# Rebuilding the fill between an edge stage and a memory stage: one scatter for the carry, gates in two passes, set-up moved earlier, index copied in halves, ring released by half heads

**Trace summary.** How to read it: one execution, slowest core, us unless ns; L and a number is a source line. 1 busy time by engine, 2 the same in 40 slices (tenths; PEclk the granted TensorE clock), 3 DMA queues, 4 the chain that set the end, 5 groups by cost and what they waited for, 6 DMA issues and landing times.

```text
span 14968.6 us, 232582 instructions
## 1 busy us (share of the span) xinstructions
PE 9545.5 (64%) x66479; PEld 8378.3 (56%) x66479; DVE 8865.5 (59%) x30656; ACT 5649.0 (38%) x15157; POOL 10474.6 (70%) x10645
## 2 busy tenths in 40 slices
PE   1456630000577777777777777777777777777775
PEld 0355530000466666666666666666666666666665
DVE  9777753332565566665666655666556666566662
ACT  0133310000244444444444444444444444444442
POOL 0377777776277777777777777777777777777777
PEclk9866655555688888888888888888888888888887
DMA  4000002221133333333333333333333333333333
GB/s 196 7 6 6 6 13 22 22 23 18 51 103 102 103 104 102 103 103 102 106 103 103 102 103 105 104 102 103 103 103 105 102 103 103 102 105 104 103 102 97
DMA packets 586586, 1256.97 MB, mean 84 GB/s; under 512 B 208263, under 2 KB 310154, under 8 KB 576524
## 3 DMA queue, kind: packets, MB, share of 16 engines
q0 software_dynamic: 468992, 1091.11, 27.0%
q1 hardware_dynamic: 106844, 139.09, 2.7%
q10 hardware_dynamic: 9648, 13.01, 0.3%
HBM read 1154.47 MB, written 88.03 MB: 83 GB/s over the span
## 4 chain that ended last, share of the span: by engine, by line
POOL 21%; PE 21%; issue 14%; DVE 13%; DMA 3%; ACT 2%; DVEq 0%; POOLq 0%; PEldq 0%; ACTq 0%
POOL ring L1417 21%; PE kT_ps L1576 6%; PE v_ps L1577 5%; DMA ring<-in_memory,index 3%; PE wide L1557 2%; PE wide L1441 1%; DVE pair_sum L1986 1%; DVE pair_sum L1982 1%; DVE found L1988 1%; PE wide L1450 1%; DVE vals_i L1947 1%; DVE z L1802 1%; PE wide L1467 1%; DVE rest L1946 1%; ACT std L1626 1%
## 5 line engine op out<-in xcount | busy, mean ns | idle before, releaser
L1417 POOL DMA_INDIRECT ring<-in_memory,index x8192 | 8100.5, 989 | 2695.7 <-issue 2470.2
L1576 PE MATMUL kT_ps<-diag,ring 128*128 128x128 f32 x16384 | 3719.4, 314 | 1115.5 <-DMA ring<-in_memory,index 1026.3
L1576 PEld LDWEIGHTS kT_ps<-diag,ring 128*128 128x128 f32 x16384 | 2996.3, 228 | 1214.2 <-issue 1054.6
L1577 PE MATMUL v_ps<-ring,diag 128*128 128x128 f32 x16384 | 3648.2, 310 | 0.0
L1577 PEld LDWEIGHTS v_ps<-ring,diag 128*128 128x128 f32 x16384 | 2967.7, 226 | 0.0
L770 POOL DMA_INDIRECT sorted_src<-moved,place x1120 | 1164.1, 1039 | 924.2 <-DVE place L682 592.0
L1752 ACT ACTIVATE diag<-ident,mem_w 128x128 f32<-128x128 f32 x4096 | 1244.5, 386 | 0.2 <-issue 0.2
L851 POOL DMA_INDIRECT rows<-node_table,index x1056 | 999.4, 946 | 341.5 <-issue 334.5
L1814 DVE SCALAR_TENSOR_TENSOR x<-wide,w_exp,x 128x128 f32<-128x128 f32 x512 | 179.2, 350 | 1695.0 <-PE wide L1433 1694.9
L913 PE MATMUL ends_ps<-ident,ends 128*32 128x128 f32 x3 | 0.8, 412 | 1408.2 <-DVEq L1029 1408.2
L913 PEld LDWEIGHTS ends_ps<-ident,ends 128*32 128x32 f32 x3 | 0.3, 122 | 1408.4 <-DVEq L1029 1408.3
(11 more groups left out here) (486 smaller groups left out, 20831.6 us busy)
## 6 DMA issues: line engine op xcount, KB each, us to landing
ring<-in_memory,index POOLq DMA_INDIRECT x8192
running<-zero_row SPq DMA_DIRECT2D x48, 1024.0 KB
routed<-in_route_wr SPq DMA_DIRECT2D x128, 257.0 KB
sorted_src<-moved,place POOLq DMA_INDIRECT x1120, 2.1
rows<-node_table,index POOLq DMA_INDIRECT x1056, 2.9
segment_first<-zero_row SPq DMA_DIRECT2D x16, 1024.0 KB
running<-state ACTq DMA_DIRECT2D x66, 192.0 KB, 2.1
adjT<-in_adjT SPq DMA_DIRECT2D x128, 64.0 KB
```

The source lines that it names most:

```text
L1417: pool.indirect_dma_start(out=ring[:, (h % 2) * TOP + k, :], out_offset=None, in_=io["memory"], in_offset=bass.IndirectOffsetOnAxis(ap=ind ...
L1576: pe.matmul(kT_ps[:, 0:D], row[:, 0:D], d, start=(k == 0), stop=(k == TOP - 1))
L1577: last = pe.matmul(v_ps[:, 0:D], d, row[:, D:2 * D], start=(k == 0), stop=(k == TOP - 1))
```

**Timings so far.**

| | before |
|---|---|
| median of the runs | 14962.2 us |
| the profiled execution, its own time | 14970.35 us |
| its span in the trace | 14968.6 us |
| PE busy | 9545.5 us (64%) |
| VectorE (DVE) busy | 8865.5 us (59%) |
| ScalarE (ACT) busy | 5649.0 us (38%) |
| GpSimd (POOL) busy | 10474.6 us (70%) |
| of it the ring gathers of line 1417, 8192 of them | 8100.5 us, mean 989 ns |
| idle before these gathers | 2695.7 us, of it "issue" 2470.2 us |

**Reference program.**

```python
# layer 0, ffn: graph attention over 524288 edges gives every one of 8192 nodes its expert gates
e = leaky_relu(a_src[src] + a_dst[dst], 0.2)
ee = exp(e - segment_max(e, dst)[dst])
alpha = ee / (segment_sum(ee, dst)[dst] + 1e-16)          # self loops included
agg = segment_sum(h[src] * alpha[:, :, None], dst) + b_gat
scores = layernorm(agg).reshape(M, 4, 4).mean(1)
w = softmax(top_k(scores, 2))                              # gates of 4 experts

# layer 3, ffn: product-key memory; per token and head 16 of 16384 rows are fetched
scores, idx = top_k(einsum(q, pk_keys), 16)                # two halves
final_scores, final_indices = top_k(scores0[..., :, None] + scores1[..., None, :], 16)
w = softmax(final_scores)
# k = sum_j w_j * keys_table[index_j], v = sum_j w_j * values_table[index_j]; causal attention per head; @ Wo
```

**Change tried.** The carry's rows are scattered to their nodes by one indirect DMA into a zeroed table `carried_nodes`, which is read back by one plain load, in place of 64 gathers. 20 of the 64 gathers of `running` are issued at the end of the edge stage and 44 at the start of `later_layers`. `node_gates` is gone: its arithmetic is `gate_columns`, run for node column 0 within the first layer of batch 0, and for the other 63 columns in pieces in hops 15 to 35 of batch 0; its tiles lie in the memory of the ring and the diagonals. The weight loads, the folded key matmuls and the constants are issued in earlier stages. In the steady state VectorE copies the index, in two halves; GpSimd waits for `diag_used` before each half head; the first eight diagonals of a head are written by eight `tensor_scalar` operations in place of one `tensor_tensor`.

```diff
 # edge_softmax, GpSimd, after the last turn
+            for h in range(EARLY_STATES):
+                gather_state(pool, m, h)
+            pool.wait_ge(carried_ready, 2)
+            pool.nop(nofuse=True)
+            pool.indirect_dma_start(
+                out=m["carried_nodes"], out_offset=bass.IndirectOffsetOnAxis(ap=m["carried_place"][:, 0:1], axis=0),
+                in_=m["carried_row"][:, :], in_offset=None, bounds_check=NODES - 1, oob_is_err=False)\
+                .then_inc(m["carried_scattered"], 16)
...
 # edge_softmax, SyncE, before the turns
+            for name, tile in list(L.items()) + [("wqT", wqT), ("keysT", keysT), ("route", route)]:
+                sp.dma_start(tile[tuple([slice(None)] * len(tile.shape))], io[name]).then_inc(s_weights, 16)
...
 # edge_softmax, TensorE, before the turns
+            pe.wait_ge(s_weights, 16 * (len(L) + 3))
+            for j in range(16):
+                last = pe.matmul(fold_ps[j // 4][:, (j % 4) * KEYS:(j % 4 + 1) * KEYS], wqT[:, j, :], keysT[:, j, :],
+                                 start=True, stop=True)
+            last.then_inc(s_folded, 1)
...
 # node_gates, removed
-            for h in range(HI):
-                pool.indirect_dma_start(
-                    out=state[:, h, :], out_offset=None, in_=m["running"],
-                    in_offset=bass.IndirectOffsetOnAxis(ap=last_place[:, h:h + 1], axis=0)).then_inc(s_rows, 16)
-                pool.indirect_dma_start(
-                    out=carried[:, h, :], out_offset=None, in_=m["carried_in"],
-                    in_offset=bass.IndirectOffsetOnAxis(ap=last_part[:, h:h + 1], axis=0)).then_inc(s_carried, 16)
...
 # later_layers
+        gate_passes = (slice(0, GATED_FIRST), slice(GATED_FIRST, HI))
+        GATE_HOP, GATE_MARKS = 15, (5, 11, 17)
...
+                if extra and hop >= GATE_HOP:
+                    extra(hop - GATE_HOP)
...
 # later_layers, SyncE
+            sp.wait_ge(m["carried_scattered"], 16)
+            sp.dma_start(gate_carried, m["carried_nodes"].rearrange("(p n) c -> p n c", p=P))\
+                .then_inc(S["carried_in"], 16)
...
 # later_layers, GpSimd
+            for h in range(EARLY_STATES, HI):
+                gather_state(pool, m, h)
+
             def body(b, front, choice, back):
+                if isinstance(b, int) and b == 2:
+                    pool.wait_ge(S["gated"], 2)
+                    pool.nop(nofuse=True)
                 if back:
-                    wait(pool, S["chosen"], b - 1)
-                    for j in range(4):
-                        wait(pool, rows_in[j], 16 * TOP * 2 * (b - 2))
-                    pool.nop(nofuse=True)
-                    pool.tensor_copy(index[:, :], index_next[:, :]).then_inc(S["index_copied"], 1)
-                    wait(pool, S["index_copied"], b - 1)
-                    pool.nop(nofuse=True)
                     for h in range(HEADS):
                         n = HEADS * (b - 2) + h
-                        wait(pool, S["rows_used"], n - 1)
-                        pool.nop(nofuse=True)
+                        if h % 4 == 0:
+                            wait(pool, S["index_copied"], 2 * (b - 2) + h // 4 + 1)
+                            pool.nop(nofuse=True)
                         for k in range(TOP):
+                            if k % HALF == 0:
+                                wait(pool, S["diag_used"], 2 * (n - 2) + k // HALF + 1)
+                                pool.nop(nofuse=True)
                             pool.indirect_dma_start(
...
 # later_layers, VectorE
+            def copy_index(batch, half):
+
+                for j in range(4):
+                    wait(dve, rows_in[j], 16 * TOP * (2 * batch - 1 + half))
+                cols = slice(half * 4 * TOP, (half + 1) * 4 * TOP)
+                plain()
+                dve.tensor_copy(index[:, cols], index_next[:, cols]).then_inc(S["index_copied"], 1)
...
                 if part == 4:
                     if j == 0:
-                        wait(dve, S["index_copied"], batch)
+                        wait(dve, S["index_copied"], 2 * batch)
...
                     if j == 3:
                         dve.sem_inc(S["chosen"], 1)
+                        copy_index(batch, 0)
...
             def weights_on_diagonals(n, h):
 
                 wait(dve, S["diag_used"], 2 * n - 1)
-                w = mem_w[:, h * TOP:h * TOP + HALF]
-                dve.tensor_tensor(diag[:, 0, :].rearrange("p (k t) -> p k t", k=HALF),
-                                  ident[:, :].unsqueeze(1).to_broadcast([P, HALF, P]),
-                                  w.unsqueeze(2).to_broadcast([P, HALF, P]), ALU.mult).then_inc(S["diag_ready"], 1)
+                for k in range(HALF):
+                    last = dve.tensor_scalar(diag[:, 0, k * P:(k + 1) * P], ident[:, :],
+                                             mem_w[:, h * TOP + k:h * TOP + k + 1], None, ALU.mult)
+                last.then_inc(S["diag_ready"], 1)
...
                 if has_choice:
+                    copy_index(b - 1, 1)
```

More of the change, by code:

```diff
@@ L169, in build, with lasting @@
             sort_edges(nc, io, locals())
-        edge_softmax(nc, io, locals())
-        node_gates(nc, io, locals())
-        later_layers(nc, io, locals())
+        later = ExitStack()
+        with later:
+            def lasting(name):
+                return later.enter_context(nc.semaphore(fresh(name)))
+            L = {n: sb(n, shape, F32, later) for n, shape in WEIGHTS.items()}
+            edge_w, eps1_ident = sb("edge_w", [P, MHA_HEADS * P], F32, later), sb("eps1_ident", [P, P], F32, later)
+            w_sim = sb("w_sim", [P, 4, 4 * KEYS], F32, later)
+            routed_expert = sb("routed_expert", [P, B], I32, later)
+            eps_ln = sb("eps_ln", [P, 1], F32, later)
+            ring = sb("ring", [P, RING, 2 * D], F32, later)
+            diag = sb("diag", [P, 2, HALF * P], F32, later)
+            some, crossing = sb("has_edges", [P, HI], F32, later), sb("crossing", [P, HI], F32, later)
+            own_score = sb("own_score", [P, HI, 4], F32, later)
+            last_place = sb("last_place", [P, HI], I32, later)
+            carried_row, carried_place = sb("carried_row", [P, NCH], F32, later), sb("carried_place", [P, 1], I32, later)
+            ring_words = ring[:, :, :].rearrange("p r c -> p (r c)")
+            node_state = ring_words[:, 0:HI * NCH].rearrange("p (n c) -> p n c", c=NCH)
+            first_state, other_states, carried_scattered = (
+                lasting(n) for n in ("first_state", "other_states", "carried_scattered"))
+            edge_softmax(nc, io, locals())
+            later_layers(nc, io, locals())
 def one_hots(dve, m, g, buf):
@@ L237, in _ @@
                                pattern=[[1, P]], channel_multiplier=-1).then_inc(consts, 1)
+            causal, head_mask = m["causal"], m["head_mask"]
+            pool.memset(causal[:, :], 0.0).then_inc(later_consts, 1)
+            for tile, pattern, first, per_part in (
+                    (m["count16"], [[1, TOP]], 0, 0), (m["head_base"], [[KEYS * KEYS, HEADS], [0, TOP]], 0, 0),
+                    (m["rank"], [[-1, 4]], 4, 0), (m["node_id"], [[1, HI]], 1, HI), (m["part_id"], [[0, 1]], 1, 1)):
+                pool.iota(tile[:, :], pattern, base=first, channel_multiplier=per_part,
+                          allow_small_or_imprecise_dtypes=True).then_inc(later_consts, 1)
+            pool.affine_select(out=head_mask[:, :], in_=ones[:, 0:MHA_HEADS], compare_op=ALU.is_ge, fill=0.0,
+                               base=0, pattern=[[-16, MHA_HEADS]], channel_multiplier=1).then_inc(later_consts, 1)
+            pool.wait_ge(later_consts, 7)
+            pool.affine_select(out=causal[:, :], in_=causal[:, :], compare_op=ALU.is_ge, fill=-BIG, base=0,
+                               pattern=[[-1, P]], channel_multiplier=1).then_inc(later_consts, 1)
+            pool.affine_select(out=head_mask[:, :], in_=head_mask[:, :], compare_op=ALU.is_ge, fill=0.0,
+                               base=15, pattern=[[16, MHA_HEADS]], channel_multiplier=-1).then_inc(later_consts, 1)
+            pool.wait_ge(later_consts, 9)
         @block.sync
@@ L855, in _ @@
             more_turns(pool, used, TURNS, turn)
+            for q in range(2):
+                pool.wait_ge(stored[q], 16 * (used + 1))
+                pool.nop(nofuse=True)
+            pool.wait_ge(places_ready, 1)
+            pool.nop(nofuse=True)
[7 more added lines that the diff above has]
+                .then_inc(m["carried_scattered"], 16)
         @block.sync
@@ new lines, in _ @@
+            own.link(dve.tensor_tensor(m["carried_place"][:, :], target_ps[:, H:H + 1], settled[:, :], ALU.add))
+            has, crossing, own_score = m["some"], m["crossing"], m["own_score"]
+            own.link(dve.tensor_scalar(last_edge[:, :], end[:, :], -1.0, 0.0, ALU.add, ALU.max))
+            partition_of(dve, own, m, last_part[:, :], last_edge[:, :])
```

(152 more changed lines are left out.)

321 lines of the change are left out of this document (91 added, 230 removed).

**Outcome.** New time over old: 0.9568, so faster.

The kernel took 14315.46 us (median of four runs, 14303.78 to 14317.13) where the kernel before took 14960.9 us: a ratio of 0.9568, 95% interval 0.9551 to 0.9584. The forecast was 14,380 us. In the profiled execution the span fell from 14968.6 to 14302.0 us.

What follows compares the result with a forecast made beforehand. GpSimd's row gathers were taken to set the memory stage's pace. From 14,962 us, 400 (of 600) came off there and 180 net in the fill: 14,382 us, predicted as 14,380, range 14,220 to 14,570.

Steps and rivals of the forecast that it cites:

- GpSimd sets the pace before the change: Memory stage: GpSimd issued about 1,500 operations over 2,000 us, nearly all row gathers, with waits of only 32.9 and 22.3 us.
- The short diagonal operations free 200 us of gathers: Memory stage: eight short operations let gathers in between; 512 long ones with mean stretch near 0.4 us cost 200 us.
- 320 us of waits and 80 us for the copy will go: Memory stage, GpSimd: slot and landed-row waits about 5 us a batch, index copy with its wait 1 to 1.5 us.
- TensorE and the chain will give back part; I take 400 of 600: Memory stage: TensorE and the VectorE-ScalarE-TensorE chain return part of the 600 us gain; 400 us taken.
- rival for the slow side: Diagonals: eight take up to 2.24 us against 1.23; VectorE's chain paces every head, 15,300 us; slower given 0.02.
- The fill, 180 us: Carry to first layer falls from 250 to about 30 us; less VectorE work in batch 0 and set-up, net 180 us.
- about 30 had been left standing: Fill, carry to first layer: a scatter, one load and a one-column gate pass remain, about 30 us.
- 20 had been taken: Batch 0: the second gate pass adds some 40 us of VectorE work, half of it on the path.
- The 20 us for the set-up in the edge stage: Edge stage: the set-up was to cost 20 us there.

**Why the prediction was right in its sum and wrong in its parts.**

The change made the kernel 645 us faster: some 205 us in the fill and 440 us in the memory stage (the kernel with the rebuilt fill alone took 14,756 us, the kernel after 14,315). The forecast was 180 and 400.

**The main cause** is that in the memory stage GpSimd and TensorE stop each other far less. GpSimd fetches the rows of a head with 16 gathers into a ring that holds two heads, and TensorE uses them up. TensorE's waits for rows fell from 1026 us to 128 us. Three parts of the change do this, and they don't add up. The condition for all is that GpSimd may refill a part of the ring when half a head is used up and not a whole one: with that alone put back the kernel took 14,779 us, 464 more, no better than with all three put back (14,756). On top of it, the index copy taken off GpSimd and the short diagonal operations bring another 262 us together (14,578 without both, 14,315 with both), but 229 and 164 us when one of them is added alone.

**GpSimd sets the pace before the change: right only in part.** The prediction read it off GpSimd's waits, which were short beside its gathers. GpSimd's own work, 8192 gathers at 0.989 us, an issue gap of 0.302 us at each and some 186 us of stops for the index, adds up to 10,760 of the memory stage's 10,961 us. But work taken off GpSimd came off the time only in part or not at all. With the eight short diagonal operations alone in the kernel before, the gathers took 220 us less and the kernel 103 us less. With the index copy moved as well, the fill rebuilt and the refill still by whole heads, the two parts brought nothing: 10,963 us of memory stage without them, 10,988 with them. Under whole-head refill the two engines set the pace by turns. GpSimd plainly sets it once the refill goes by half heads: with the index copy and the long diagonal operation put back, 8192 gathers at 0.984 us with their gaps are 10,535 us, its stops for the index about 190 us more, against 10,774 measured.

**The short diagonal operations free 200 us of gathers: right in size, but hardly on the path.** The gathers' busy time fell by 208 us in the kernel after. What the gathers that began during a diagonal operation lost fell from 197 to 19 us; most of the rest, 28 us, came from gathers that met other VectorE operations (tensor_tensor on `pair_sum`) less often. With this part alone in the kernel before the gathers' time fell by 220 us, but the time by 103 us, since GpSimd then waited 93 us more for slots. Put back alone in the finished kernel, the long operation costs 34 us.

**320 us of waits and 80 us for the copy will go: wrong as a list.** The prediction priced each wait of GpSimd as time to be taken away. (Its rows give 307 us and not 320: 55.2 us over 11.5 batches, for 64.) The waits at the index copy did go, 129.1 + 57.8 us and 18.4 us of copies, less the gap of 0.3 us that stays at each. The waits for slots did not: beyond the gap they were 168 - 57 = 110 us before and are 213 - 125 = 88 us after. They are the difference between two sides that run at nearly one pace, and much of what GpSimd gains elsewhere turns into such a wait. The step that was sized worst is the refill by half heads. In the list it was worth its slot waits, 32.9 us over 11.5 batches or 183 us in all. Added alone to the rebuilt fill it did bring 178 us, but with the other two parts in place it is worth 464.

**"TensorE and the chain will give back part; I take 400 of 600": near in size, and not worked out.** The 400 was a choice, so that 440 came out is in part luck. What is given back isn't a share; the other engines set a floor. With two of 16 gathers left out the kernel took 14,259 us: the other engines need about 10,461 us. The kernel after has 10,515. GpSimd's own work now adds up to 8192 times (0.963 + 0.302) us, 10,363 us. The prediction named this floor as its rival for the slow side, from the longer VectorE work of the diagonals, and priced it at 15,300 us with 2.24 us a head. Eight took 1.70 us a head where the one operation had taken 1.23, and VectorE's share of the chain that ended last did rise from 13% to 34%, but at a pace that left the kernel faster.

**The fill, 180 us: some 20 to 40 us short.** With the rebuilt fill alone the kernel was 202 us faster than the kernel before beside it (14,755.6 against 14,957.1), with the memory stage unchanged to 2 us. Carry to first layer fell from 250.1 to 15.5 us, where about 30 had been left standing. From the first layer to the first ring gather the time grew from 195.7 to 218.4 us, 23 us for the gates now done there; 20 had been taken. The 20 us for the set-up in the edge stage did not appear: the last gather of that stage starts between 3,522 and 3,539 us in the eight traces with the rebuilt fill, and at 3,532 and 3,535 us in the two without.

**What stays open.** First, why VectorE's index copy, on top of the short diagonal operations, brings nothing or even costs under whole-head refill. The short operations alone, in the kernel before, had a memory stage of 10,854 us; with both it was 10,988 us. These two differ in the fill as well, and no run separates it. Second, how much of the gain comes through TensorE's clock. Its mean granted clock in the memory stage was 0.85 of full speed (a mix of its two levels) in the kernel before and 0.88 after, and the same matmuls kept TensorE busy for 8,392 us before and 8,114 after. The kernels with whole-head refill, and the one with half-head refill as its only steady-state part, have 0.85 to 0.86, all others 0.87 or 0.88. A TensorE that waits less and a higher clock went together here; no run holds the clock fixed, so part of why the three parts bring more together than singly may lie there.

**What to carry to other kernels.**

Where a producer and a consumer share a ring and run at nearly one pace, look first at how much of the ring one wait releases: a lead of two whole heads, handed back a whole head at a time, lost 464 us in 14,300, and the same relief of GpSimd that is worth 262 us with half-head release was worth nothing with it. Don't add up the waits of the engine that sets the pace. Measure the pace of the other side once by itself (here, with an eighth of the gathers left out), and take the slower of the two as the floor. And undo parts both one at a time and all together: undone one at a time, two of these three looked like 34 and 99 us; together they are 262.

**What the runs showed of the hardware.**

Whether VectorE holds up a gather issued by GpSimd depends on the moment at which the gather starts. In the kernel before, a gather that started 0.26 us after a 1.23 us tensor_tensor with both inputs in SBUF took 1.78 us and ended 0.81 us after that operation did. Where the gather came first, by 0.25 us, neither was slower (timeline of the kernel before):

```profile
9034.55 0.95 POOL L1417 DMA_INDIRECT ring<-in_memory,index  x1 [0.30 <-issue]
...
9034.80 1.22 DVE L2010 TENSOR_TENSOR diag<-ident,mem_w 128x1024 f32<-128x1024 f32 x1
```

Both hold for all 512 of these operations in that trace. The 353 gathers that started at least 0.1 us after one of them did, and over 0.15 us before its end, ended 0.81 to 0.83 us after it, whenever they had started. The 285 that had started over 0.1 us before it took 0.94 to 1.01 us, as if alone, and so did the 111 that started in its last 0.1 us (0.94 to 0.96 us). So a gather is stopped near its start, with 0.82 us of its 0.95 still to do, or not at all.

The Trainium skill, in "SBUF — State Buffer", section "SBUF: two separate sides", has a VectorE operation with two SBUF inputs and a GpSimd operation that reads SBUF (as a gather does its index) share a port pair under an exclusive lock, held for the whole instruction by whichever starts first. The trace agrees where the VectorE operation starts first, and not where the gather does: there the tensor_tensor took its usual 1.22 us (none of the 512 took over 1.30), so the gather lets go of the ports, or has not asked for them, for most of its 0.95 us.

The kind of operation counts beside its length. Eight operations of 128x128 took the same time with one tensor operand and a scale by a column as with two tensors (medians of 281 and 283 ns, 1.70 us for eight). Some 610 gathers began during such an operation in either kernel: with the first kind they lost 19 us in all, at most 0.14 us each, with the second 61 us. The mean gather was 963 ns with the first and 971 ns with the second; with one operation of 128x1024 it was 981 ns.
